# Block-masked attention: scores, value products, sums and selections in one ring of four PSUM banks

## What was changed

Banks 4 to 7 become one ring. `turns` lists their users in the order in which PE comes to them: the two banks of a step's second scores, then the value product, sum, expansion or selection of that step. User i takes bank i modulo 4, and `claim_shared` waits for ACT to have read user i - 4: an exponential or a copy. Sums and selections get an explicit wait for the copies they read. ACT reads from the bank that the ring gives.

```diff
-        second_ps = [c.bank(4 + k) for k in range(3)]
-        av_ps = c.bank(7)
+        shared_ps = [c.bank(4 + k) for k in range(4)]
...
+        def turns():
+
+            users = []
+            for n in range(QUADS):
+                for x in range(steps):
+                    users += [("exp", n, x, 0), ("exp", n, x, 1)]
+                    users += av_of_step(n, x)
+            users += [item for kind, item in after_steps() if kind == "av"]
+            return users, {user: i for i, user in enumerate(users)}
+
         at_ring, at_av = positions()
+        users, turn_of = turns()
+
+        def shared(*user):
+            return shared_ps[turn_of[user] % 4]
...
-            def claim_av(*item):
-
-                wait_from(pe, av_taken, at_av[item])
+            def claim_shared(*claimed):
+
+                exps, copies = 0, 0
+                for user in claimed:
+                    i = turn_of[user] - 4
+                    if i >= 0 and users[i][0] == "exp":
+                        _, n, x, h = users[i]
+                        exps = max(exps, 2 * (n * steps + x) + h + 1)
+                    elif i >= 0:
+                        copies = max(copies, at_av[users[i]] + 1)
+                wait_from(pe, exp_done, exps)
+                wait_from(pe, av_taken, copies)
+                return [shared(*user) for user in claimed]
...
-                unit = 2 * (n * steps + x)
-                wait_from(pe, exp_done, unit - 1)
+                out = claim_shared(("exp", n, x, 0), ("exp", n, x, 1))
...
-                        pe.matmul(second_ps[(unit + h) % 3][:, at:at + 2 * P], k_stack[rows_of(h), gp, keys],
+                        pe.matmul(out[h][:, at:at + 2 * P], k_stack[rows_of(h), gp, keys],
...
-            def sum_up(n, half):
+            def sum_up(av_ps, n, half):
+
+                pe.wait_ge(av_taken, at_av["av", n, 8 * half + 7] + 1)
...
-            def select(n, half):
+            def select(av_ps, n, half):
 
                 pe.wait_ge(sel_ready, n + 1)
+                pe.wait_ge(av_taken, at_av["av", n, 15] + 1)
...
             def values(item):
-                claim_av(*item)
+                av_ps, = claim_shared(item)
...
-                    act.activation(out, second_ps[(unit + h) % 3], ACT.Exp, scale=SCALE).then_inc(exp_done, 1)
+                    act.activation(out, shared("exp", n, x, h), ACT.Exp, scale=SCALE).then_inc(exp_done, 1)
...
                 act.wait_ge(av_given, at_av[item] + 1)
+                av_ps = shared(*item)
```

More of the change, by code:

```diff
@@ L2298, in second, with attend @@
                             "p (b o) -> p b o", o=1).to_broadcast([64, 4, BLK])
-                        mm = pe.matmul(second_ps[(unit + h) % 3][:, at:at + 2 * P], onehot[rows_of(h), keys], far,
+                        mm = pe.matmul(out[h][:, at:at + 2 * P], onehot[rows_of(h), keys], far,
                                        start=False, stop=True)
                 mm.then_inc(s2_done, 1)
-            def attend(n, part):
+            def attend(av_ps, n, part):
                 p, half = part // 2 % 2, part % 2
@@ L2321, in sum_up, with expand @@
                 mm.then_inc(av_given, 1)
-            def expand(n):
+            def expand(av_ps, n):
                 pe.wait_ge(keep_ready, n + 1)
@@ L2344, in values @@
             def values(item):
-                claim_av(*item)
+                av_ps, = claim_shared(item)
                 what, n, rest = item[0], item[1], item[2:]
                 if what == "av":
-                    attend(n, *rest)
+                    attend(av_ps, n, *rest)
                 elif what == "lsum":
-                    sum_up(n, *rest)
+                    sum_up(av_ps, n, *rest)
                 elif what == "expand":
-                    expand(n)
+                    expand(av_ps, n)
                 else:
-                    select(n, *rest)
+                    select(av_ps, n, *rest)
             def ring(item):
```

## The computation

```python
block_mask = block_scores > THRESH                    # 64 x 64 blocks of queries and keys
full_mask = broadcast(block_mask) | eye
scores = jnp.einsum('bhid,bhjd->bhij', q, k) * SCALE
scores = jnp.where(full_mask, scores, -jnp.inf)
attn = jax.nn.softmax(scores, axis=-1)
block_max = attn.reshape(b, NH, nb, BS, nb, BS).max(axis=(3, 5))
smask = block_max > THRESH                            # blocks kept
attn = jnp.where(broadcast(smask) | eye, attn, 0.0)
out = jnp.einsum('bhij,bhjd->bhid', attn, v)
return out.transpose(0, 2, 1, 3).reshape(b, s, NH * D) @ wo.T
```

## Where the time went without the edit

| | |
|---|---|
| time, median of three runs | 2301.79 us (2299.62 to 2306.74) |
| time of the profiled execution | 2307.08 us |
| its span | 2305.2 us |
| PE busy over the span | 1764.3 us (77%) |
| DVE busy over the span | 1460.1 us (63%) |
| ACT busy over the span | 1054.6 us (46%) |
| first to last exponential of the stage | 1139.0 to 1621.8 us |

### One profiled run, no edit

The page is one execution under the profiler, slowest core; times in us unless marked ns, Lnnn a source line. Parts: engine busy times, 40 slices in busy tenths (PEclk is TensorE's granted clock), DMA queues, the critical chain, the costliest instruction groups (busy, mean ns, idle before and its releaser), DMA issues. The chain is left out here.

```text
span 2305.2 us, 43260 instructions
## 1 busy us (share of the span) xinstructions
PE 1764.3 (77%) x17447; PEld 983.5 (43%) x17447; DVE 1460.1 (63%) x2776; ACT 1054.6 (46%) x1909; POOL 162.3 (7%) x143
## 2 busy tenths in 40 slices
PE   4724368998999489974588888888583688886998
PEld 2512234444444256642144444454352344434665
DVE  4477855665666567775977777760325877743666
ACT  2122225664666322232287777778320266673221
POOL 0000000111121110031000000000023000000000
PEclk8756678999999689986599999999786599996999
DMA  1000000000000000018000000000107200000001
GB/s 36 0 0 0 0 27 1 1 1 1 1 1 2 1 18 17 21 56 192 1 2 2 2 2 2 2 2 2 34 9 187 33 2 2 2 2 8 17 17 32
DMA packets 32099, 42.58 MB, mean 18 GB/s; under 512 B 3876, under 2 KB 23608, under 8 KB 31800
## 3 DMA queue, kind: packets, MB, share of 16 engines
q1 hardware_dynamic: 31928, 40.13, 7.1%
HBM read 26.49 MB, written 13.63 MB: 17 GB/s over the span
## 5 line engine op out<-in xcount | busy, mean ns | idle before, releaser
L2500 DVE TENSOR_REDUCE blm_tops<-psum 128x16 f32<-128x1024 f32 x256 | 306.7, 1221 | 86.8 <-PE psum L2268 83.1
L2424 ACT ACTIVATE blm_e<-psum 128x512 f32<-128x512 f32 x512 | 278.5, 596 | 44.9 <-PE psum L2299 44.3
L946 ACT ACTIVATE wide_e<-psum,wide_minus_top 128x1024 f32<-128x1024 f32 x128 | 143.5, 1121 | 135.5 <-DVE wide_minus_top L1031 135.5
L1844 DVE TENSOR_REDUCE cau_tops<-psum 128x2 f32<-128x1024 f32 (+1 forms) x192 | 175.3, 953 | 46.0 <-PE psum L1679 33.1
L1802 ACT ACTIVATE cau_e<-psum 128x512 f32<-128x512 f32 (+1 forms) x320 | 160.9, 556 | 81.1 <-PE psum L1707 47.4
L1031 DVE TENSOR_REDUCE wide_minus_top<-psum 128x1 f32<-128x1024 f32 x128 | 150.8, 1220 | 35.7 <-PE psum L848 35.7
L439 DVE SCALAR_TENSOR_TENSOR x_res<-psum,moe_comb,x_res 128x128 f32<-128x128 f32 x528 | 148.6, 344 | 38.2 <-PE psum L382 37.0
L848 PE MATMUL psum<-wide_kt,wide_qt 64*128 64x512 f32 x512 | 150.9, 667 | 24.2 <-ACT wide_e L946 13.4
L382 PEld LDWEIGHTS psum<-moe_w,moe_prod 128*128 128x128 f32 x1056 | 138.5, 191 | 62.8 <-issue 62.4
L1036 DVE COPY wide_et<-psum 128x512 f32<-128x512 f32 x128 | 88.5, 691 | 119.0 <-PE psum L866 117.4
L2294 PE MATMUL psum<-blk_q_stack,blk_k_stack 64*128 64x256 bf16 x1024 | 130.9, 278 | 37.8 <-ACT blm_e L2424 37.8
(11 more groups left out here) (347 smaller groups left out, 2898.7 us busy)
## 6 DMA issues: line engine op xcount, KB each, us to landing
moe_w<-in_l1f_weights_dram SPq DMA_DIRECT2D x17, 193.5 KB, 2.4
rows_blk<-prep_blk_parts SPq DMA_DIRECT2D x8, 384.0 KB, 4.4
rows_rot<-prep_rot_parts SPq DMA_DIRECT2D x8, 384.0 KB, 4.7
moe_w<-in_l3f_weights_dram SPq DMA_DIRECT2D x16, 192.0 KB, 2.3
rows_blk<-prep_blk_parts SPq DMA_DIRECT2D x8, 256.0 KB, 4.4
blk_q_stack<-rows_blk SPq DMA_DIRECT2D x8, 256.0 KB, 7.7
blk_k_stack<-rows_blk SPq DMA_DIRECT2D x8, 256.0 KB, 10.0
rows_rot<-prep_rot_parts SPq DMA_DIRECT2D x8, 256.0 KB, 4.8
```

Of the source, the lines that this page charges most:

```text
L946: act.activation(e[h][:, :, :], score_ps(T, h), ACT.Exp, bias=minus_top[:, T, h:h + 1], accum_out=l[:, T, h:h + 1]).then_inc(exp_ready, 1)
L1844: dve.tensor_reduce(tops[:, lo // BANK, p, t, :], src[:, :, 0:hi - lo], AX.X, ALU.max).then_inc(taken, 1)
L2424: act.activation(out, second_ps[(unit + h) % 3], ACT.Exp, scale=SCALE).then_inc(exp_done, 1)
L2500: dve.tensor_reduce(tops[:, 2 * p:2 * p + 2, t, lo // BLK:(lo + BANK) // BLK], src.rearrange("p h (b j) -> p h b j", j=BLK), AX.X, ALU.max ...
```

## On the chip

The kernel now needs 1.6% less time.

| | before | after |
|---|---|---|
| time, median of four runs | 2303.45 us (2299.62 to 2306.74) | 2264.75 us (2264.27 to 2268.34) |
| ratio, 95% interval | | 0.9841 (0.9818 to 0.9865) |
| span of the profiled execution | 2305.2 us | 2262.5 us |
| first to last exponential of the stage | 482.8 us (1139.0 to 1621.8) | 448.4 us (1133.5 to 1581.9) |

The change makes the kernel 38.7 us faster by the medians. Of the 42.7 us between the two profiled spans, 34.4 us lie between the stage's first and last exponential; 5.5 us lie ahead of that and 2.8 us behind, in code that is the same; executions of one kernel differ by as much (2299.62 to 2306.74 us before).

A forecast was written before the change was run, and what follows sets the result against it. A PE-ACT loop behind the three-bank ring was taken to set the pace, with ACT the limit afterwards. Up to 0.37 us from each of 128 pairs, 47 us, three quarters counted: about 35 us, to 2267 us, range 2250 to 2290.

The forecast's parts named there:

- Where the gain was sought: Blocked-attention stage, PE-ACT loop behind the three-bank ring: score step after a copy waits for the copy only, one exponential (0.55 us) earlier.
- So ACT becomes the limit: Steady pair of steps: ACT's 2.70 us of work sets the pace after the change; up to 0.37 us of 3.07 goes.
- the remaining loop: Steady pair: copy 0.59, handover 0.11, scores and maxima product 0.75, value product to copy 1.14; 2.59 us, under ACT's 2.70.
- its handover of 0.11 us: Term of the remaining loop between ACT's copy and PE's scores, put at 0.11 us of 2.59.
- The sum: Whole stage: 128 pairs give 47 us at most; three quarters counted since some pairs keep their stalls, about 35 us.
- The way to slower: Products after a sum or selection wait one exponential longer: 40 x 0.55 = 22 us, no gain elsewhere, 2324 us; slower 0.04.

## Review

### Why the prediction was right in its time and wrong in what limits the kernel afterwards

**Main cause.** Every second step's scores had to wait until an exponential behind a copy was done, because the scores had only three banks to take in turn; with four banks shared in turn they need only the copy. With that one wait put back in place of the wait for each bank's last user, the kernel took 2295.18 us, 0.9977 (0.9959 to 0.9994) of the time before, against 0.9841 with the change: some 31 of 36.6 us are this wait. The time foretold was 2267 us, the time measured 2264.75 us.

**Where the gain was sought: right.** The prediction read, from PE's 0.48 us stop behind each first exponential, that the three-bank ring holds a loop between PE and ACT, and that the change takes one exponential (0.55 us) out of it. PE's idle time ahead of the scores fell from 37.8 to 9.5 us, and a steady pair of steps, from one copy of a value product to the next, from 3.07 to 2.62 us.

**"So ACT becomes the limit": wrong.** It set ACT's work at 1.09 + 1.09 + 0.52 = 2.70 us per pair and held the remaining loop of 2.59 us to fit under it. The pairs settled at 2.62 us, below that floor. The 2.70 us were made of two pairs of exponentials with a gap between; run without one, four take 2.06 us, and in the last of the eight quads, where PE has no first scores (those from which DVE takes the maxima) to compute, ACT did the same five operations in 2.44 us. The loop is what remains: copy 0.59, handover from the copy's end to the first matmul 0.14, scores and first scores 0.75, product until the next copy 1.14 us, in sum 2.62. Two runs show it. With each exponential cut to half of its columns, the pair stayed at 2.62 to 2.63 us while ACT sat idle 0.79 us of it. With one wait fewer ahead of the scores, the handover fell from 0.14 to 0.06 us and the pair to 2.53 us; PE did the same matmuls in that, so PE's own work did not set 2.62 us. The prediction had this loop in hand, 0.03 us short, and gave the limit to the wrong one of two near numbers. That it came so near is luck too: its handover of 0.11 us took the first of two exponentials to end after 0.55 us, half of their 1.09, but one takes 0.60 us, so the scores followed it by 0.06 us in the kernel before. The other 0.08 us of the 0.14 is the price of a second wait that the change itself adds ahead of the scores. The Trainium skill, page "ScalarE: Activation LUTs", section "What ACT_TABLE_LOAD costs", says that an ACTIVATE with immediate scale and bias takes 186 ns plus 0.833 ns per column and that back-to-back ones overlap by about 93 ns; estimates from these figures are 0.61 us for one of 512 columns and 2.17 us for four in a row. The trace agrees roughly, with 0.59 to 0.62 us for one and 2.06 us for four, which overlap here by 0.10 to 0.13 us.

**The sum: right by errors that cancel.** It took 0.37 us from each of 128 pairs, 47 us, and counted three quarters, 35 us. The steady pairs gave more, 0.43 us, but fewer had it to give: 42 steady pairs with first scores, and 10 in the last quad with 0.41 us, some 22 us of the 27.1 us by which those 84 of the 127 intervals from copy to copy shrank that hold exponentials alone. Twenty of these, held by DVE's maxima, turning or counting, kept their 3.5 to 4.8 us. Intervals with a sum or selection gave another 5.8 us, of which the prediction said that they keep their stalls. That is a gain it left out: products, sums and selections no longer wait for the copy ahead of them in one bank. With the scores' old wait kept and only the bank freed, these intervals took 121.8 us, as against 128.0 before and 122.2 with the change, and the kernel was 0.23% faster, some 5 us (interval 0.06 to 0.41%).

**The way to slower: didn't happen.** A product behind a sum or selection does wait for a later exponential in the ring, but PE's idle time ahead of all 2048 product matmuls is 0.7 us after the change:

```profile
L2332 PE MATMUL psum<-blm_e,blk_v 128*32 128x256 f32 x2048 | 139.6, 389 | 0.7 <-issue 0.4
```

What stays open: how much of the remaining stalls DVE's chain of maxima sets. It was not tried to shorten that chain; delaying it came with some 20 us more (2285.43 us with the value product issued ahead of the first scores).

### What to carry to other kernels

When an engine stops at the same place for the same time in every round, write down the loop that returns there, with each handover, beside each engine's own work in the round; the largest is the next limit, and an engine's own work is to be read where it runs without gaps, not from operations with gaps between. The Trainium skill, page "Perfetto Trace Analysis", section "Optimization Strategy", says that the same gap repeating on the engine that should be saturated can mean too few buffers; this case's 0.48 us stop of PE is one, and it went with the order in which four banks take turns, with no bank added. Before moving work on an engine that others feed from, ask what it delays: a new order on PE, the value product ahead of the first scores, took 0.02 to 0.10 us off 25 pairs and made the kernel some 20 us slower, as DVE's idle time ahead of its maxima rose from 62.6 to 80.9 us.

### What the runs showed of the hardware

A second wait ahead of PE's scores is not free, even if it has long been satisfied: beside the wait that ends last it lengthened the handover from ACT to PE by 0.08 to 0.10 us. PE's idle time was 0.69 us with one wait and 0.78 with two ahead of the scores, pairs took 3.06 and 3.15 us, and in the changed kernel 2.53 us with one and 2.62 with two. The traces record the extra wait as an instruction of its own in PE's queue, 51 ns long; with the change (first row) there are 160 more of them than where the scores wait once (second row):

```profile
L29 PEldq EVENT_SEMAPHORE  x262: 51/51/51, 243.2 to 2253.1; - x131
L29 PEldq EVENT_SEMAPHORE  x102: 51/51/51, 240.5 to 2253.8; - x102
```

With one wait the first weight load of the scores starts 0.06 us after the copy's end (1402.76 to 1402.82). With two, the extra instruction is the one that waits for the copy; it starts 0.04 us after the copy's end (1385.39 to 1385.43) and the load 0.08 us behind it. Where the wait on the extra instruction is the one long satisfied, no such price shows: in the kernel before, a product behind a sum has one that ran 1.7 us earlier, and its weight load starts 0.05 us after the copy's end (1202.71 to 1202.76). The Trainium skill, page "Perfetto Trace Analysis", section "Identifying Dependency Chains", says that an instruction waiting on multiple engines may have EventSemaphore instructions inserted ahead of it; the traces show them here where both waits are on one engine, ACT.
